# New order and turn of the stages on all four compute engines of a software-pipelined graph network block

**Profiler page.** How to read it: one execution, slowest core, us unless ns; L and a number is a source line. 1 busy time by engine, 2 the same in 40 slices (tenths; PEclk the granted TensorE clock), 3 DMA queues, 4 the chain that set the end, 5 groups by cost and what they waited for, 6 DMA issues and landing times.

```text
span 498.2 us, 14971 instructions
## 1 busy us (share of the span) xinstructions
PE 471.5 (95%) x3428; PEld 423.6 (85%) x3428; DVE 433.4 (87%) x1885; ACT 399.8 (80%) x1476; POOL 324.8 (65%) x492
## 2 busy tenths in 40 slices
PE   4588999999999999999999999999999999999875
PEld 1366899999999999999999999999999999999853
DVE  6987898889989998999989998999989999898654
ACT  3258888888888888888888888888888888888831
POOL 3435776676766776677767766777666766776631
PEclk9999999999999999999999999999999999999996
DMA  7111111111011111111111111110111111000001
GB/s 210 45 33 34 36 56 33 56 55 57 23 54 54 54 40 46 54 54 42 34 53 54 54 33 53 54 54 30 46 54 54 54 33 53 22 24 25 21 23 42
DMA packets 29146, 23.70 MB, mean 48 GB/s; under 512 B 1976, under 2 KB 28860, under 8 KB 29120
## 3 DMA queue, kind: packets, MB, share of 16 engines
q1 hardware_dynamic: 27328, 21.44, 14.0%
q10 hardware_dynamic: 1792, 1.98, 1.5%
HBM read 14.56 MB, written 8.39 MB: 46 GB/s over the span
## 4 chain that ended last, share of the span: by engine, by line
PE 84%; issue 3%; DVE 1%; POOL 1%; ACT 1%; ACTq 0%; POOLq 0%; DVEq 0%
PE pA L913 11%; PE pY L925 6%; PE pX L886 6%; PE pY L926 6%; PE pY L927 6%; PE pX L887 6%; PE pX L888 6%; PE pC L950 5%; PE pA L906 5%; PE pF L969 3%; PE pF L970 3%; PE pF L971 3%; PE pH L958 3%; PE pZ L898 3%; PE pZ L895 3%
## 5 line engine op out<-in xcount | busy, mean ns | idle before, releaser
L437 ACT ACTIVATE L<-L,nmax 128x128 f32<-128x128 f32 x256 | 99.1, 391 | 5.0 <-DVE nmax L739 3.6
L331 POOL TENSOR_TENSOR h_lo<-h,h_hi 128x512 fp32r<-128x512 f32 x64 | 82.2, 1284 | 20.8 <-ACT h_hi L488 20.5
L347 POOL TENSOR_TENSOR P<-L,rsum 128x512 f32<-128x512 f32 x64 | 66.6, 1041 | 38.8 <-DVE rsum L745 38.7
L925 PE MATMUL pY<-w_hi,h_hi 128*128 128x258 f32 x256 | 76.2, 297 | 1.4 <-POOL h_lo L331 1.4
L926 PE MATMUL pY<-w_lo,h_hi 128*128 128x258 f32 x256 | 72.6, 284 | 0.0
L927 PE MATMUL pY<-w_hi,h_lo 128*128 128x258 f32 x256 | 72.2, 282 | 0.0
L453 ACT ACTIVATE elu_e<-pA,minus_ones 128x512 f32<-128x512 f32 x64 | 44.0, 688 | 32.0 <-PE pA L913 32.0
L913 PE MATMUL pA<-PT,xl 128*128 128x128 f32 x512 | 67.7, 275 | 0.0
L751 DVE SCALAR_TENSOR_TENSOR h<-elu_e,pA 128x512 f32<-128x512 f32 x64 | 44.0, 688 | 22.7 <-ACT elu_e L453 20.0
L913 PEld LDWEIGHTS pA<-PT,xl 128*128 128x128 f32 x512 | 62.2, 192 | 0.1
L739 DVE CUSTOM_DVE_ANT_0 L<-pZ,L 128x128 f32<-128x128 f32 x256 | 58.8, 286 | 3.1 <-ACT L L432 3.0
(11 more groups left out here) (154 smaller groups left out, 1601.4 us busy)
## 6 DMA issues: line engine op xcount, KB each, us to landing
x_all<-in_x SPq DMA_DIRECT2D x32, 256.0 KB, 2.8
out<-x_all SPq DMA_DIRECT2D x32, 256.0 KB, 2.2
adj_all<-in_adj SPq DMA_DIRECT2D x32, 128.0 KB, 2.5
x_all<-in_L_gnn_W ACTq DMA_DIRECT2D x2, 512.0 KB, 6.8
rhs<-lhs SPq DMA_DIRECT2D x64, 6.0 KB
rhs<-lhs SPq DMA_DIRECT2D x64, 1.0 KB
x_all<-in_L_gnn_weights ACTq DMA_DIRECT2D x2, 256.0 KB, 7.9
x_all<-in_L_gnn_att_src ACTq DMA_DIRECT2D x1, 128.0 KB, 7.0
```

Of the source, the lines that this page charges most:

```text
L331: pool.tensor_tensor(h1_lo[p][:, :, :].rearrange("p a b -> p (a b)"), h1[p][:, :], h1_hi[p][:, :, :].rearrange("p a b -> p (a b)").bitcast ...
L347: pool.tensor_tensor(P1[p][:, :, :], L1[p][:, :, :], rsum1[p][:, :].unsqueeze(2).broadcast_to([128, H, 128]), ALU.mult).then_inc(s_P1, 1)
L437: last = act.activation(L1[p][:, h, :], L1[p][:, h, :], ACT.Exp, bias=nmax1[p][:, h:h + 1], scale=-1.0, accum_out=sum1[p][:, h:h + 1])
L925: pe.matmul(pY[:, 0:C2], h1_hi[p][:, k, :], w2_hi[:, k, :], start=(k == 0), stop=False)
```

**Old kernel.**

| Quantity | before |
|---|---|
| median of the runs | 499.34 us |
| runs | 499.34, 500.34, 498.61 us |
| profiled execution, own time | recorded only as its span, next row |
| profiled execution, span | 498.2 us |
| PE busy (share of the span) | 471.5 us (95%) |
| DVE busy | 433.4 us (87%) |
| ACT busy | 399.8 us (80%) |
| POOL busy | 324.8 us (65%) |
| chain that ended last: share on PE | 84% |

**Reference program.**

```python
h = max(layernorm(x), 0)
# layer 1: 4 heads; layer 2 (one head, out = attn^T @ xl + b2) reads the elu of layer 1
xl   = h @ W                                   # (64, 128, heads, features)
e    = leaky_relu(asrc[:, :, None] + adst[:, None], 0.2)
attn = softmax(where(mask, e, -1e9), axis=1)   # mask = (adj > 0) | eye
h    = elu(einsum('bsdh,bshf->bdhf', attn, xl) + b1)
x    = x + layer2(h)
h    = max(layernorm(x), 0)
x    = x + h + sum_over_directions(h @ weights.T) + bias[adj].sum(axis=2)
```

**Patch.** The four stage lists get another order, and some stages another number. A stage that moves from the end of a list to its front with its number raised by one (as `extra1` of ACT) keeps its place in the endless cycle. No stage's body is changed.

```diff
-            pipeline(pool, [(inverse_std1, -3), (low_w1, -2), (mask_off_diagonal, -2), (add_bias2, 1), (low_w2, -1), (inverse_std2, 4), (normalise1, 0), (normalise2, 3), (split_h1, 1)])
+            pipeline(pool, [(low_w1, -1), (add_bias2, 2), (inverse_std1, -3), (low_w2, -2), (inverse_std2, 4), (normalise2, 3), (normalise1, 0), (split_h1, 1), (mask_off_diagonal, -3)])
-            pipeline(act, [(high_w1, -4), (copy_b1, -4), (exp1, 1), (relu_h, -1), (elu_exp, 2), (score_rows2, 3), (exp2, 4), (no_edges, -4), (score_rows1, -1), (high_w2, -2), (high_h1, 2), (extra1, 0), (copy_PT2, 4), (features2, 3), (copy_PT1, 1), (place_label_rows, 4), (relu_h2, 5), (extra2, 3)])
+            pipeline(act, [(extra1, 1), (copy_PT2, 5), (place_label_rows, 4), (high_w1, -5), (relu_h2, 6), (copy_PT1, 2), (extra2, 4), (copy_b1, -3), (exp1, 1), (relu_h, -1), (exp2, 4), (elu_exp, 2), (score_rows2, 3), (high_w2, -1), (no_edges, -4), (features2, 3), (score_rows1, -1), (high_h1, 2)])
-            pipeline(dve, [(features1, 1), (sum_w3, 0), (recip1, 1), (low_h, -1), (largest_labels, 6), (largest_of_rows, 6), (weigh_w2_dst, 0), (count1, 0), (count2, 3), (elu_max, 2), (recip2, 4), (stats1, -4), (weigh_w2_src, -1), (weigh_w1_src, -2), (layer_norm2, 5), (release1, -4), (low_rows1, -1), (aggregate1, -4), (residual2, 6), (leaky1, 0), (release2, 4), (layer_norm1, -2), (residual1, 4), (label_terms, 3), (take_off_excess, 1), (split_w3, 0), (low_h2, 5), (stats2, 4), (leaky2, 3), (aggregate2, 4), (high_scores2, 2), (weigh_w1_dst, -2), (zero_counts, 2), (low_scores2, 2), (largest_label, 9)])
+            pipeline(dve, [(low_h, -1), (recip2, 4), (largest_labels, 6), (layer_norm2, 5), (recip1, 1), (elu_max, 2), (weigh_w2_dst, 0), (layer_norm1, -2), (release2, 4), (take_off_excess, 1), (stats1, -4), (weigh_w1_src, -2), (residual2, 6), (weigh_w1_dst, -2), (release1, -4), (zero_counts, 2), (low_rows1, -1), (leaky1, 0), (low_h2, 5), (largest_label, 9), (aggregate1, -4), (residual1, 4), (features1, 0), (label_terms, 2), (stats2, 4), (weigh_w2_src, -1), (aggregate2, 4), (leaky2, 3), (high_scores2, 2), (count2, 3), (count1, 0), (largest_of_rows, 6), (sum_w3, 0), (low_scores2, 2), (split_w3, 1)])
-            pipeline(pe, [(spread_b1, -1), (transpose_P1, 2), (transpose_h2, 6), (attend2, 5), (sum_w2, 1), (scores2, 4), (project2, 3), (transpose_h, -1), (transpose_w3, 0), (attend1, 2), (transpose_scores2, 3), (scores1, 0), (convolve, 6), (score_terms1, -1), (project1, 0), (transpose_P2, 4), (gather_top_label, 8)])
+            pipeline(pe, [(transpose_h2, 6), (attend2, 5), (scores2, 4), (project2, 3), (transpose_h, -1), (sum_w2, 1), (spread_b1, -1), (attend1, 2), (convolve, 6), (transpose_scores2, 3), (score_terms1, -1), (scores1, 0), (gather_top_label, 8), (transpose_P2, 4), (project1, 0), (transpose_P1, 1), (transpose_w3, 1)])
```

**Effect.** New time over old: 1.0087, so slower.

The changed kernel takes 504.15 us (median of four runs, 502.82 to 505.38) against 499.68 us for the kernel before. The ratio is 1.0087, with a 95% interval of 1.0063 to 1.0112: the change makes the kernel 0.9% slower. The profiled execution has a span of 503.7 us against 498.2 us.

What follows compares the result with a forecast made beforehand. The prediction took TensorE, busy throughout the middle, to set the time, with gains only at the two ends. From 499.3 us it took 2 us off for the end, giving 497.3 us, range 492 to 503 us.

Steps and rivals of the forecast that it cites:

- the middle: From 278.1 to 440 us TensorE is always busy; a new order cannot shorten this, only open gaps; no change counted.
- the end: Layer 2 chain: `exp2` put ahead of `elu_exp` and `score_rows2` saves 0.6 us in each of about three turns, about 2 us.
- the start: TensorE's waits for `layer_norm1` (5.4 us) and `low_h` (4.4 us): earlier `layer_norm1` helps, W2 split before W1 hurts; taken as cancelling.
- The way to the other side: Closer pairs cost TensorE 0.1 us in each of some 53 middle turns, 5 us, ending near 502.5 us; slower: chance 0.33.

**Why the prediction was wrong.**

The measured outcome, 504.15 us against 499.68 us, has one main cause: in the new order `layer_norm1` on VectorE starts while GpSimd runs `normalise1`, is held until that has ended (0.79 us on average in place of 0.53 before and 0.41 undisturbed), and so delays `low_rows1` and with it `transpose_h2` on TensorE. The settled turn (mean turn of the middle from 200 to 440 us) goes from 7.04 to 7.20 us. With `normalise1` issued in two halves and every list as in the change, `layer_norm1` took 0.41 us, the turn 7.06 us, and the kernel 0.9975 (0.9963 to 0.9987) of the time before, where the change has 1.0087 (1.0063 to 1.0112). With `layer_norm1` moved ahead of `recip1`, so that it is done before `normalise1` starts, the kernel took 0.9976 (0.9963 to 0.9989).

The prediction, 497.3 us in a range of 492 to 503, held that the middle would keep its time, that the end would give 2 us, and that the start would cancel out.

1. **The step that failed: "No stage's work changes, so a new order cannot shorten this stretch; it can only open gaps in it", with the middle then put into the sum as zero.** The work was the same but not the duration: an instruction of VectorE nearly doubled beside GpSimd, and the gaps that this opened on TensorE cost 5.8 us over 63 turns in the profiled execution, where the sum had nothing. The sign of this was in the trace of before, where `layer_norm1` took 407 ns at the least and 680 ns at the most for the same shape, the long ones beside `mask_off_diagonal` of GpSimd. The other half of the sentence, that the stretch cannot become shorter, failed too, by little: with the collision away three turns of four reach 6.98 to 7.0 us against 7.03 before, and the 63 turns took 440.4 us (`layer_norm1` ahead of `recip1`) and 440.1 us (halves) against 441.0, although the fourth turn, 7.25 to 7.3 us, leaves the settled mean at 7.06.
2. **The way to the other side** was named with nearly the right size, 0.1 us a turn, 5 us, 502.5 us; measured were 0.09 us a turn over all 63 and 0.16 us in the settled part. Of its two mechanisms, `low_rows1` just ahead of `transpose_h2` is where TensorE waited (4.2 us from 250 to 440 us, gone with the collision). What was missing is why `low_rows1` came late. `transpose_P2`, the other one, shows no wait there. The chances gave slower by over 0.3% only 0.33.
3. **The end** came near the forecast, in part by luck: 2 us forecast, 1.8 us measured from the last `attend1` on. The mechanism, the new place of ScalarE's `exp2`, was not tested alone, but the traces show it: in the old order `exp2` of the last graph but two and of the last but one started 1.84 and 1.26 us after the end of `leaky2`, which feeds it, and in the new order 0.04 us after; TensorE's wait for the normalised P fell from 4.1 to 1.9 us. Half of the 1.8 us or more belongs to a later fall of TensorE's clock (last section).
4. **The start** was taken as cancelling and lost 1.5 us in the profiled execution. The first `score_terms1` started at 18.61 us against 15.63 us before, because two casts of VectorE ahead of it took 1.96 and 2.31 us beside GpSimd's splits of the weights, where they took 0.18 and 0.17 us before. (TensorE's wait for it, 7.9 us against 2.8, is longer still since the first transposition, as forecast, came sooner, at 8.03 us against 12.12.) With those splits back in their old order it started at 15.77 us, but another instruction was held instead, and the first `attend1` came only 0.3 us sooner, at 505.90 us for the kernel; what sets the length of the start stays open.
5. **The range** ended at 503 us, 1.15 us short. Its slow side, 502.5 us, was the end's gain and a loss in the middle; it had no room for a loss at the start as well.

Without the collision the new order is worth little: in both runs that take it away some 0.25% by the ratio (0.9976 and 0.9975) and 0.7 us by the medians, where the sum gave 2 us. In the profiled execution of the run with halves the middle gave 0.9 us and the end 1.8, and the start took back 1.7.

The place of `layer_norm1` alone is not the cause: in the kernel before, with this stage moved behind `elu_max` and nothing else, it was not held, took 0.41 us, and the kernel took 1.0025 (1.0013 to 1.0037) of its time. With `layer_norm1` moved back behind `leaky1` in the changed kernel it met `mask_off_diagonal` and `add_bias2` in turn instead, took 0.69 us, and the kernel 508.55 us, part of which was a start 3.9 us longer.

**What to carry to other kernels.**

When stages are reordered on several engines, write down not only who waits for whom but also what GpSimd runs at the moment each VectorE instruction starts: a stage whose duration varies in the trace at one shape may be one that is held, and it is one if its end follows that of a GpSimd instruction by a constant (0.15 us here). Such time counts as busy, not as waiting. Where the pair can't be separated by order, a GpSimd instruction cut into two can give VectorE a place to get in, here in the settled turns, at up to 0.27 us more of GpSimd's time and 1.1% less of the kernel's. Moving the stage elsewhere helps only as far as it meets less of GpSimd's work there: ahead of `recip1` it took 0.45 us on average, behind `leaky1` still 0.69.

**What the runs showed of the hardware.**

`layer_norm1`, a tensor_scalar from SBUF to SBUF, ended 0.15 us after the GpSimd instruction that held it: `normalise1` (257.52 and 257.67 us), `add_bias2` (263.05 and 263.20 us) and, in the kernel before, `mask_off_diagonal` (263.41 and 263.55 us). The casts of the start behave alike: the two ended at 15.48 and 17.77 us where `low_w2` and `low_w1` ended at 15.45 and 17.74, and a third cast that lay between them (15.39 us) took its usual 0.16 us.

Not every GpSimd instruction holds it: in the kernel before, `layer_norm1` took 0.41 us from 32.69 us on, while the second instruction of `inverse_std1`, two elements wide, ran from 32.38 to 33.13 us. Nor is every VectorE instruction held: `elu_max`, which reads PSUM and SBUF, took its usual 0.66 us and `stats1`, with one SBUF input, its usual 0.42 us beside GpSimd work in the same trace.

The Trainium skill, page "SBUF — State Buffer", section "SBUF: two separate sides", says that VectorE and GpSimd share one pair of ports, that whichever starts first, a GpSimd instruction or a VectorE instruction in a two-port mode or with two SBUF inputs, has it for the whole instruction, and that the other fully blocks. The traces agree for the held instructions, with the 0.15 us after the end as the mark, and the run with `normalise1` in halves, 0.41 us in place of 0.79, shows that the hold goes by instruction and not by the amount of work; beside `inverse_std1` they do not agree. Whether `layer_norm1` ran in a two-port mode no run here shows.

At the end of the run TensorE's granted clock falls, at a moment that differs between executions. In the kernel before it was 0.70 from 489 to 492 us and 0.50, the lower level of 1.2 GHz, from 492 to 496 us, after a stretch in which TensorE was busy for 2.38 of 4.00 us; in the kernel after it was still 1.00 from 490 to 498 us:

```profile
485.00:489.00 4.00, 2.38 (x12) 1.52 (x12) 2.48 (x11) 1.20 (x5) 1.10 (x3) 1.00 0.06 22
489.00:492.00 3.00, 1.81 (x9) 1.44 (x9) 1.87 (x6) 0.00 (x0) 0.74 (x2) 0.70 0.17 58
492.00:496.00 4.00, 2.69 (x11) 1.65 (x9) 1.66 (x6) 0.38 (x1) 0.00 (x0) 0.50 0.00 0
```

```profile
490.00:498.00 8.00, 4.66 (x25) 3.00 (x25) 5.01 (x16) 1.66 (x6) 1.88 (x5) 1.00 0.10 34
```

This bears on the end's gain of 1.8 us. From the last `attend1` to the third-last `convolve` both kernels ran at 1.00 and took 10.99 us (old order) and 9.30 us (new); behind that the moment of the fall matters. Five profiled executions have the new order in all that still runs at the end. In two of them, the change and the run with halves, the clock fell some 4 us before the end, and the end took 21.9 us. In three, with `layer_norm1` behind `leaky1`, with it ahead of `recip1`, and with the splits put back, it fell 9 to 11 us before the end, and the end took 22.8 to 23.3 us. The kernel before, where it fell 8 us before the end, took 23.7 us. So with the clock falling at about the same time only 0.4 to 1.0 us of the gain is left for the order.
